# A 64-channel linear layer on four 64x64 tiles of TensorE, in a spectral convolution

**Profile.** One profiled execution on the slowest core, in us unless ns is written; L12 is line 12 of the kernel. 1 busy time (PEld: TensorE's weight loads), 2 busy tenths in 40 slices (PEclk: granted clock), 3 DMA queues, 4 the chain that ended last, 5 costly groups with the idle time before them and its releaser, 6 DMA issues.

```text
span 2714.4 us, 64501 instructions
## 1 busy us (share of the span) xinstructions
PE 2396.9 (88%) x24037; PEld 2065.2 (76%) x24037; DVE 1541.7 (57%) x2311; ACT 1478.4 (54%) x2500; POOL 575.0 (21%) x525
## 2 busy tenths in 40 slices
PE   5667667667657999999999999999999999999999
PEld 2233223324544999989999998999999999999999
DVE  0000000002778777767777776777677677777754
ACT  2323323224877666656665665666566566666643
POOL 0000000001007333323232322323232232333300
PEclk8888888888776999999999999999999999999999
DMA  9999999997421888878787877888788788888888
GB/s 397 420 420 420 421 420 420 421 421 261 90 69 75 294 297 293 294 270 299 288 298 275 298 289 270 294 290 294 274 294 293 267 297 290 298 293 296 294 317 307
DMA packets 163870, 822.53 MB, mean 303 GB/s; under 512 B 64786, under 2 KB 65292, under 8 KB 65292
## 3 DMA queue, kind: packets, MB, share of 16 engines
q1 hardware_dynamic: 163164, 818.76, 80.6%
q0 software_dynamic: 432, 0.21, 0.1%
HBM read 550.69 MB, written 268.44 MB: 302 GB/s over the span
## 4 chain that ended last, share of the span: by engine, by line
PE 76%; DMA 14%; ACT 3%; issue 3%; POOL 2%; DVE 1%; SPq 0%; ACTq 0%; DVEq 0%; POOLq 0%
PE bank L559 34%; PE bank L526 17%; DMA ring<-in_x 14%; PE bank L552 8%; PE bank L537 8%; PE bank L384 5%; PE bank L417 2%; POOL copies L340 2%; PE bank L400 2%; ACT ring L227 1%; PE bank L473 1%; PE bank L369 0%; SPq L247 0%; ACT ring L640 0%; ACT spec L214 0%
## 5 line engine op out<-in xcount | busy, mean ns | idle before, releaser
L559 PE MATMUL bank<-w_blk,xt 128*128 128x128 f32 x8192 | 1082.8, 275 | 4.7 <-ACT xt L715 4.7
L559 PEld LDWEIGHTS bank<-w_blk,xt 128*128 128x128 f32 x8192 | 997.9, 192 | 20.0 <-ACT xt L715 6.4
L715 ACT COPY xt<-bank 128x512 f32<-128x512 f32 x1024 | 599.6, 586 | 707.5 <-PE bank L526 707.4
L903 DVE TENSOR_TENSOR ring<-bank,ring 128x512 f32<-128x512 f32 x1024 | 708.4, 692 | 482.9 <-PE bank L559 482.9
L526 PE MATMUL bank<-ident,ring 128*128 128x128 f32 x4096 | 960.6, 273 | 14.2 <-issue 14.2
L340 POOL COPY copies<-spec 124x504 bf16 (+1 forms) x512 | 563.2, 1103 | 1376.1 <-PE bank L537 1223.1
L526 PEld LDWEIGHTS bank<-ident,ring 128*128 128x128 f32 x4096 | 582.5, 143 | 63.0 <-issue 23.4
L537 PE MATMUL bank<-inv_w,copies 124*128 124x256 bf16 x2048 | 510.2, 282 | 17.7 <-POOL copies L340 17.2
L384 PE MATMUL bank<-ring,dft_h 128*32 128x512 f32 x2048 | 302.6, 726 | 194.3 <-DMA ring<-in_x 162.1
L196 DVE COPY spec<-bank 128x336 f32<-128x336 f32 x64 | 47.7, 746 | 605.3 <-PE bank L400 599.9
L888 DVE SCALAR_TENSOR_TENSOR brest<-b,part,bank 126x512 f32<-126x512 bf16 x512 | 378.2, 739 | 15.4 <-ACT b L720 12.2
(11 more groups left out here) (49 smaller groups left out, 883.1 us busy)
## 6 DMA issues: line engine op xcount, KB each, us to landing
ring<-in_x SPq DMA_DIRECT2D x512, 1024.0 KB, 8.9
out_y<-ring SPq DMA_DIRECT2D x256, 1024.0 KB, 4.8
ring<-in_k_re SPq DMA_DIRECT2D x20, 320.0 KB, 3.7
ring<-in_k_im SPq DMA_DIRECT2D x20, 320.0 KB, 4.9
dft_w<-in_t_w SPq DMA_DIRECT2D x1, 160.0 KB
inv_w<-in_t_iw POOLq DMA_DIRECT2D x1, 124.0 KB, 8.6
ident<-in_t_id SPq DMA_DIRECT2D x1, 64.0 KB
inv_h<-in_t_ih POOLq DMA_DIRECT2D x1, 63.0 KB, 10.8
```

The source lines that it names most:

```text
L559: last = pe.matmul(sub(o[:], 2 * q, [[UW, C], [1, 2]]), xt[:, u % 2, P * q:P * (q + 1)], w_blk[:], start=False, stop=q == 3, skip_group_ch ...
L715: act.copy(xt[:, u % 2, :], bank[u % 2][:]).then_inc(xt_in, 1)
L903: dve.tensor_tensor(x_unit, sub(bank[2 + u % 4][:], 0, [[1, UW], [UW, C]]), x_unit, ALU.add).then_inc(added, 1)
```

**Starting point.**

| what | value |
|---|---|
| time, median of three runs | 2714.06 us (2713.66 to 2717.49) |
| the profiled execution's own time, and its span | 2716.39 us, 2714.4 us |
| TensorE (PE) busy | 2396.9 us (88%) |
| TensorE weight loads (PEld) busy | 2065.2 us (76%) |
| VectorE (DVE) busy | 1541.7 us (57%) |
| ScalarE (ACT) busy | 1478.4 us (54%) |
| GpSimd (POOL) busy | 575.0 us (21%) |
| DMA, mean over the span | 303 GB/s |

**Task.**

```python
def conv(points, kernel_real, kernel_imag, w_lin):      # points: 16 x 256 x 256 x 64, float32
    kernel = kernel_real + 1j * kernel_imag              # 20 x 20 x 64 x 64
    fft = jnp.fft.rfftn(points, axes=(1, 2))
    idx1 = jnp.concatenate([jnp.arange(H - M1 // 2, H), jnp.arange(0, M1 // 2)])
    modes = fft[:, idx1, :M2, :]                         # M1 = M2 = 20
    modes = jnp.einsum('xyij,bxyj->bxyi', kernel, modes)
    spec = jnp.zeros((B, H, W // 2 + 1, C), dtype=fft.dtype)
    spec = spec.at[:, idx1, :M2, :].set(modes)
    ifft = jnp.fft.irfftn(spec, s=(H, W), axes=(1, 2))
    return ifft + points @ w_lin.T + points
```

**Change tried.** The weight is no longer spread over a block-diagonal 128x128 matrix: it stands once on each half of the partitions. Each 128x128 linear matmul becomes four matmuls of 64x64, one for each pair of row half and column half of the array, named by `tile_position`. The output columns of one bank then belong to one of the two row halves, so the units of a pair hold every other image column each. The transposes, the copies out of PSUM, the linear matmuls and their semaphore go by double units; the inverse matmuls along H become one of 512 columns for each bank, and a whole group along W runs at once ahead of the linear matmuls. VectorE runs its two W steps and then two adds for each double unit.

```diff
-        w_blk = sb("w_blk", [P, P], F32)
+        w_two = sb("w_two", [P, C], F32)
...
-        xt = sb("xt", [P, 2, UNIT], F32)
+        xt = sb("xt", [P, 2, 2 * UNIT], F32)
...
-            def linear(b, u):
-
-                o = bank[2 + u % 4]
-                pe.wait_ge(xt_in, b * UNITS + u + 1)
-                for q in range(4):
-                    last = pe.matmul(sub(o[:], 2 * q, [[UW, C], [1, 2]]), xt[:, u % 2, P * q:P * (q + 1)], w_blk[:],
-                                     start=False, stop=q == 3, skip_group_check=True)
-                last.then_inc(unit_done, 1)
...
+            def inverse_h(b, par, u):
...
+                first = wq * TILE_W + u // 2 % 2 * 2 * UW + u % 2
+                moving = sub(bst[par], first, [[W, C], [2, UW]])
+                pe.matmul(bank[2 + u % 4][:], inv_h[:, hh, :], moving, start=True, stop=False, skip_group_check=True)
+
+            def linear(b, d):
+
+                for q in range(2 * UNIT // P):
+                    for r in range(2):
+                        rows = slice(r * C, (r + 1) * C)
+                        for e in range(2):
+                            o = sub(bank[2 + (2 * d + r) % 4][e * C:(e + 1) * C, :], q, [[UW, C]])
+                            last = pe.matmul(o, xt[rows, d % 2, P * q + e * C:P * q + (e + 1) * C], w_two[rows, :],
+                                             start=False, stop=q == UW - 1, skip_group_check=True,
+                                             tile_position=(r * C, e * C))
+                last.then_inc(unit_done, 1)
+
+            def inverse(b, par, last=False):
+                for d in range(STEPS):
+                    turned = None if last and d + 1 == STEPS else (b, d + 1) if d + 1 < STEPS else (b + 1, 0)
+                    for half in range(2):
+                        if turned:
+                            turn_x(*turned, half)
+                        inverse_h(b, par, 2 * d + half)
+                    if not turned:
+                        pe.wait_ge(xt_in, 2 * (b * STEPS + d) + 2)
+                    group(whole_inverse_w, b, d + GROUPS + 2)
+                    linear(b, d)
...
+                for d in range(STEPS):
+                    m = d + GROUPS
+                    group(rest, b, m + 1)
+                    group(lambda _, n, v: row_part(1 - par, n, v), b, m)
+                    for r in range(2):
+                        add_x(b, 2 * d + r)
```

More of the change, by code:

```diff
@@ L45 @@
 UNITS = TILES * TILE // UNIT
+STEPS = UNITS // 2
 SLOTS_3 = 4
@@ L509, in _, with turn_x @@
                 spread(c, c % 2, 1)
[L512 to L516, removed]
+            def turn_x(n, d, half):
+                j = d // 2
+                if d % 2 == 0 and half == 0:
                     before = 2 * NB + (TILES // SLOTS_3) * n + j // SLOTS_3
                     pe.wait_ge(x_in[j % SLOTS_3], 16 * (before + 1))
[L519 to L529, removed]
+                wait(pe, xt_in, 2 * (n * STEPS + d) + half - 1)
+                base = j % SLOTS_3 * TILE + d % 2 * 2 * UNIT
+                for q in range(4):
+                    at = base + (4 * half + q) * P
+                    last = pe.transpose(bank[half][:, P * q:P * (q + 1)], ring[:, at:at + P], ident[:])
+                last.then_inc(xt_done, 1)
             def inverse_w(b, n, v, c, odd):
@@ L579, in whole_inverse_w @@
                         inverse_w(b, n, v, c, odd)
+            def inverse_h(b, par, u):
+                j = u // 4
+                hh, wq = j % 2, j // 2
+                if u == 0:
+                    pe.wait_ge(b_in, (b + 1) * GROUPS)
+                wait(pe, added, b * UNITS + u - 3)
+                first = wq * TILE_W + u // 2 % 2 * 2 * UW + u % 2
[22 more added lines that the diff above has]
+                    linear(b, d)
             for n in range(GROUPS + 2):
                 group(whole_inverse_w, 0, n)
-            for q in range(4):
-                turn_x((0, 0), 0, q)
+            for half in range(2):
+                turn_x(0, 0, half)
             inverse(0, 0)
@@ L679, in _ @@
             act.wait_ge(w_turned, 1)
-            act.copy(w_blk[:].rearrange("p (o e) -> p e o", e=2),
-                     bank[7][:, 0:P].rearrange("p (e o) -> p e o", e=2)).then_inc(w_ready, 1)
+            for e in range(2):
+                last = act.copy(w_two[e * C:(e + 1) * C, :], bank[7][e * C:(e + 1) * C, e * C:(e + 1) * C])
+            last.then_inc(w_ready, 1)
             act.wait_ge(h_done, NB * (TILES // 2))
@@ L710, in _, with take_x @@
                 take_spread(10, i)
[L712 to L715, removed]
+            def take_x(b, d, half):
+                g = b * STEPS + d
+                act.wait_ge(xt_done, 2 * g + half + 1)
+                wait(act, unit_done, g - 1)
+                act.copy(xt[:, d % 2, half * UNIT:(half + 1) * UNIT], bank[half][:]).then_inc(xt_in, 1)
             def first_part(b, n, v):
@@ L727, in inverse @@
             def inverse(b, last):
[L728 to L737, removed]
+                for d in range(STEPS):
+                    turned = None if last and d + 1 == STEPS else (b, d + 1) if d + 1 < STEPS else (b + 1, 0)
+                    m = d + GROUPS + 1
+                    if turned:
+                        take_x(*turned, 0)
+                    group(first_part, b, m)
+                    if turned:
+                        take_x(*turned, 1)
+                    group(second_part, b, m)
             first_part(0, 0, 0)
@@ L743, in _ @@
                 group(second_part, 0, n)
-            take_x(0, 0)
+            take_x(0, 0, 0)
+            take_x(0, 0, 1)
             inverse(0, False)
@@ L899, in add_x @@
                 j = u // 4
-                at = j % SLOTS_3 * TILE + (u % 4) * UNIT
-                x_unit = ring[:, at:at + UNIT].rearrange("p (w c) -> p w c", c=C)
-                dve.wait_ge(unit_done, b * UNITS + u + 1)
+                at = j % SLOTS_3 * TILE + u // 2 % 2 * 2 * UNIT + u % 2 * C
+                x_unit = sub(ring[:], at, [[2 * C, UW], [1, C]])
+                dve.wait_ge(unit_done, b * STEPS + u // 2 + 1)
                 dve.tensor_tensor(x_unit, sub(bank[2 + u % 4][:], 0, [[1, UW], [UW, C]]), x_unit,
```

**Estimate beforehand.** TensorE was taken to bound the last stage: 1.28 us linear, 0.1 us changing and 1.76 us elsewhere make a 3.14 us step against 3.56; 512 steps save 215 us, giving 2500 us, range 2430 to 2730.

**After the run.** Slower: a run takes 6.2% more time than it did.

The changed kernel took 2887.49 us (median of 4 runs, 2873.52 to 2896.05) against 2715.77 us for the kernel before (also 4 runs): a ratio of 1.0625, with a 95% interval of 1.0581 to 1.067. The profiled execution took 2896.05 us, its span is 2894.2 us.

The account below looks back on a forecast made before the run.

Parts of the forecast that it names:

- The pace on the tiles: Linear layer, last stage: a record on four tiles takes an estimated 20 ns, so 64 take 1.28 us a step.
- the rest: Last stage, outside the linear records: a double unit keeps 1.76 us, plus 0.1 us for changing between array and tiles.
- changing between the whole array and the tiles: TensorE in each double unit of the last stage: switching between whole array and tiles costs 0.1 us.
- The step that failed: Last stage: outside linear a double unit keeps 1.76 us, so the question is the pace of a record on tiles.
- the forecast step: One double unit of the last stage: 3.14 us against 3.56 before, saving 215 us over 512 steps.
- The way to slower: Linear layer: weight loads pass singly, 30 ns a record, step 3.78 us, kernel near 2827 us; any slowdown over 0.2%: 0.21.
- neither VectorE nor the data takes the lead: Last stage: VectorE needs 2.69 us a step and the DMA 2.88 us, under 3.14 us, the DMA near full.

**Why the prediction was wrong.**

The prediction was 2500 us, in a range of 2430 to 2730 us; the kernel took 2887.49 us, 6.25% more than before.

- **The main cause is that TensorE runs out of instructions.** Each linear matmul of 128x128 became four of 64x64, the matmul records went from 24,037 to 47,589, and the packets of instructions (16,384 bytes each) on queue 8 from 161 to 346. In the inverse stage one packet is used up in 1.6 steps of two units (326 packets for 512 steps), every 5 us when nothing stops, and beside the stage's data the next often comes late: TensorE then stands still in the middle of the linear layer, 265 us in 150 stops, which end some 1.3 to 1.5 us after a packet has landed. With all these instructions kept and the data of the stage cut to an eighth, the kernel took 2423 us and the stops there were gone; with the order in double units kept and the linear layer put back on the whole array it took 2702 us, also without them. With half of the columns of every linear matmul left out and as many instructions it took 2937 us with 251 us of such stops, and 124 of the 150 stops of the changed kernel stand at the same records there; with half of the linear matmuls left out it took 2634 us with none. It takes the many instructions and the data traffic together.
- **The second part is the clock, and it comes with the first.** In long stops the granted clock fell to its lower level, 1.2 GHz: behind one of 3.53 us four transposes took 1.12 us and not 0.66. The stage spent about 280 us at that level, against 14 before. The stops alone did not set how long it stayed there: with half of the columns left out the stops were the same and it was 464 us. By the steps of the trace, stops cost 0.77 us a step and the clock 0.22 us, about 390 and 115 us in all; some 30 us of the 390 are waits for x.
- **The pace on the tiles was forecast well, and a little too slow.** The prediction took 20 ns a record, 1.28 us for the 64 of a step, and 1.86 us for the rest, of which 0.1 us for changing between the whole array and the tiles had no row behind it: 3.14 us for the step. The trace has 1.09 us (17 ns a record), 1.90 us for the rest, and 2.99 us for the step where nothing stops it. By 512 x (3.57 - 2.99) = 297 us the kernel would have ended near 2420 us, and the run with an eighth of the data took 2423 us.
- **The step that failed** is the sentence that only the pace of a record on tiles was in question. The sum had the array's work, VectorE and the data, and no term for bringing four times as many linear instructions to the engine. In its place the runs showed about 350 us of stops for late packets and 115 us of lower clock, which outweigh the 297 us that the array gained. The trace before showed how the need would grow: 142 packets served the stage's 1024 units, one in 12.9 us, and the forecast step needs one in about 5 us, beside more data. It also had 5 stops for "issue" (14.2 us) that each ended behind a packet. How fast packets can come beside the data, no row of it showed.
- **The way to slower was the wrong one.** The prediction's slower case had weight loads of 64 columns pass one at a time at 30 ns a record, for 2827 us. The time came out near it by luck, by another mechanism: records came every 17 ns, and halving the columns did not change that.
- **That neither VectorE nor the data takes the lead** held for the changed kernel (30 us of waits for x at the transposes), but with little left. With data almost gone VectorE was busy for 95%, and with half of the matmuls the wait for x was 302 us.
- The Trainium skill, "TensorEngine Tiling (Array Packing)", section "Instruction Overhead", gives about 60 cycles of overhead for each matmul, so that a matmul with fewer columns than that takes no less. That next to no time was won by halving the 64 columns agrees with it (1.06 us for 64 records with 32 columns, 1.09 us with 64).

What stays open: the trace shows when a packet of instructions moves, not when it was asked for. That packets stand behind the data's in the DMA engines fits the changed kernel and all four runs, but the place where they stand was not seen.

**What to carry to other kernels.**

Before splitting matmuls into tiles, count instructions, not only array time: divide the bytes on the instruction queue by the time in which the busy stage uses them, and see what data move beside them. Stops of TensorE put down to "issue", that come again after the same number of records and each end just after a packet of instructions, were late instructions here, and were paid for a second time by the clock. An array that was faster per step so ended slower; fewer, larger matmuls, or less data beside them, brought the time back.

**What was not expected of the hardware.**

- On four 64x64 tiles float32 records came 17 ns apart with 64 moving columns, and no closer with 32 (1.09 and 1.06 us for 64 records).
- Whether the instructions were late went with the traffic and not with the length of their own transfers: 960 ns a packet with data at 269 GB/s, 1085 ns with data at 47 GB/s.
- VectorE's second W step grew from 742 to 1239 ns where it ran beside GpSimd's copy for over 0.5 us, and took 745 ns where it did not. In the inverse stage of the kernel before the two never met. Which of the two was slowed went by the order: in the inverse stage after, the copy started about 0.4 us ahead and kept its 1.09 us; ahead of that stage the W step started 0.08 us before the copy in some 30 pairs, in either kernel, and kept 744 ns while the copy took 1.57 us. The slower W step lay off the path here: the run with the whole array in double units had it at 1196 to 1231 ns and was still 0.6% faster than the kernel before.
